# A Mamba scan with a routed feed-forward block behind it: which chunks' fronts run under the scan, in what pieces, and when the pads leave

**Trace summary.** How to read it: one execution, slowest core, us unless ns; L and a number is a source line. 1 busy time by engine, 2 the same in 40 slices (tenths; PEclk the granted TensorE clock), 3 DMA queues, 4 the chain that set the end, 5 groups by cost and what they waited for, 6 DMA issues and landing times.

```text
span 487.4 us, 8453 instructions
## 1 busy us (share of the span) xinstructions
PE 382.6 (79%) x2255; PEld 269.7 (55%) x2256; DVE 300.8 (62%) x836; ACT 242.8 (50%) x579; POOL 254.0 (52%) x256
## 2 busy tenths in 40 slices
PE   2889769999970699688877867867889399999950
PEld 2646669999970333122432432432367399899940
DVE  6768114444444697699999999999644125444424
ACT  4343125656550659866564565665443045556520
POOL 6578705445551204488656876986725024444540
PEclk9989969999995699799997998998999779999995
DMA  8612725767835000000000000000002617676708
GB/s 235 184 57 73 235 55 143 192 193 194 215 84 172 1 0 0 1 1 0 1 1 12 16 17 11 18 14 13 29 12 72 203 45 192 182 207 190 211 20 258
DMA packets 38914, 45.82 MB, mean 94 GB/s; under 512 B 6194, under 2 KB 23368, under 8 KB 38880
## 3 DMA queue, kind: packets, MB, share of 16 engines
q1 hardware_dynamic: 34192, 36.94, 27.4%
q0 software_dynamic: 4544, 8.47, 4.9%
q10 hardware_dynamic: 144, 0.00, 0.0%
HBM read 34.82 MB, written 11.49 MB: 95 GB/s over the span
## 4 chain that ended last, share of the span: by engine, by line
PE 37%; DVE 20%; POOL 12%; issue 11%; DMA 8%; ACT 7%; SPq 4%; DVEq 0%; POOLq 0%; ACTq 0%
PE bank L1238 13%; PE bank L1253 12%; POOL slots L454 7%; DVE place L1076 6%; POOL place L519 4%; DMA back<-slot_y,slot_x 3%; PE bank L1352 2%; DVE place L1050 2%; DVE stats L791 2%; DMA back_sb<-back 2%; PE bank L1230 2%; SPq L311 1%; ACT rows L554 1%; PE bank L1154 1%; ACT bank L745 1%
## 5 line engine op out<-in xcount | busy, mean ns | idle before, releaser
L617 ACT ACTIVATE place<-bank,place 128x128 f32<-128x128 f32 x312 | 89.0, 368 | 95.8 <-PE bank L1238 95.8
L472 POOL DMA_INDIRECT back<-slot_y,slot_x x78 | 76.6, 982 | 107.3 <-DVE slot_y L939 79.2
L519 POOL TENSOR_TENSOR place<-place 128x512 f32<-128x512 f32 x64 | 81.1, 1274 | 32.6 <-DVE place L1076 32.0
L1238 PE MATMUL bank<-place 128*128 128x128 f32 x624 | 85.9, 284 | 0.2 <-DVE place L927 0.2
L1253 PE MATMUL bank<-wproj,place 128*128 x624 | 84.0, 278 | 1.7 <-ACT place L617 0.9
L454 POOL DMA_INDIRECT slots<-rows,slot x64 | 66.7, 1043 | 32.8 <-DVE rows L887 17.7
L1076 DVE TENSOR_TENSOR_SCAN place<-bank,place 128x512 f32<-128x512 f32 x64 | 80.7, 1262 | 0.0
L1238 PEld LDWEIGHTS bank<-place 128*128 128x128 f32 x624 | 79.0, 199 | 0.9 <-DVE place L927 0.7
L1253 PEld LDWEIGHTS bank<-wproj,place 128*128 128x128 f32 x624 | 76.6, 194 | 3.1 <-issue 2.9
L1352 PE MATMUL bank<-place,ident 128*128 128x512 f32 x128 | 71.4, 641 | 5.2 <-POOL place L519 5.2
L745 ACT ACTIVATE bank<-back_sb,a_neg 128x512 f32<-128x512 f32 x64 | 44.1, 690 | 40.8 <-DVE place L1076 40.7
(11 more groups left out here) (147 smaller groups left out, 462.5 us busy)
## 6 DMA issues: line engine op xcount, KB each, us to landing
place<-in_L_ffn_Wfc_b_dram SPq DMA_DIRECT2D x78, 258.0 KB
slot_x<-slots SPq DMA_DIRECT2D x78, 65.0 KB
back_sb<-back SPq DMA_DIRECT2D x8, 512.0 KB, 6.0
back<-slot_y,slot_x POOLq DMA_INDIRECT x78, 3.3
slots<-pad_rows SPq DMA_DIRECT2D x16, 65.0 KB, 2.0
xres<-_attn_hidden_states_dram SPq DMA_DIRECT2D x4, 256.0 KB, 3.7
slots<-rows,slot POOLq DMA_INDIRECT x64, 2.4
out_dram<-xres SPq DMA_DIRECT2D x4, 256.0 KB, 2.4
```

Of the source, the lines that this page charges most:

```text
L472: pool.indirect_dma_start(out=back_dram[:, :], out_offset=bass.IndirectOffsetOnAxis(ap=slot_x[:, r, ID:ID + 1].bitcast(I32), axis=0), in_= ...
L519: pool.tensor_tensor(seen[:, s % 4, :], state[:, n, :], c_sb[:, s % 4, :], ALU.mult).then_inc(seen_ok, 1)
L617: ins = nc.scalar.activation(slot_h[:, r % NEAR, h, :], bank[FC_BANK[r % NEAR]][:, h * P:(h + 1) * P], ACT.Gelu_apprx_tanh, bias=slot_w[:, ...
L1238: ins = nc.tensor.matmul(bank[FC_BANK[r % NEAR]][:, h * P:(h + 1) * P], slot_w[:, r, h * P:(h + 1) * P], slot_xT[:, r % NEAR, :], start=Tr ...
```

**Starting point.**

- median of 3 runs (lowest, highest): 491.65 us (491.04, 494.61)
- the profiled execution: time, span: 489.21 us, 487.4 us
- granted TensorE clock, mean: 0.919 of full speed
- busy: PE, DVE, ACT, POOL: 382.6, 300.8, 242.8, 254.0 us
- scan (L1076) x64, drive (L1050) x64: 1,262 and 674 ns each
- idle of DVE ahead of L1050, mostly for TensorE's L1334: 9.2 us
- POOL multiplication with C (L519) x64, send (L454) x64: 1,274 and 1,043 ns each
- the last product of the scan's states (L1352) starts: 346.36 us
- the experts' first transpose (L1230) after it starts: 389.92 us

**Reference program.**

```
x = x + 0.5 * ffn(layernorm(x))        # x: 2048 rows x 128
x = x + mamba(layernorm(x))
x = x + 0.5 * ffn(layernorm(x))
# ffn: gelu(x Wfc_s + b) Wproj_s + b, and the two best of 8 experts (hidden 512)
#      by the logits x Wr, each times its gate
# mamba: per channel and state n (16 states):
#      h[t] = exp(delta[t] A[n]) h[t-1] + delta[t] u[t] B[t, n]
#      y[t] = sum_n h[t] C[t, n] + D u[t];  out = concat(y, z) W_out
```

**Change tried.** Only the fronts of chunks 0 and 1 run under the scan now, those of chunks 2 and 3 behind it. Each of the two is spread over 25 steps, counted by `at`, steps since the end of its chunk, with the choice and the slots cut into five and four pieces whose semaphores are waited for at the next piece. B has two PSUM banks and is spread two steps ahead; per step TensorE's order is B, the front's piece, the sum, C. The output product and the transpose of the front use the bank of the chunk's sum. The pads' places are computed with the last chunk's slots, and SyncE sends the pads when it has them, ahead of the plan.

```diff
@@ -320,11 +321,12 @@
         def known(i):
             return isinstance(i, int)
 
-        B_BANK, C_BANK, DECAY_BANK, SUM_BANK = 0, 1, (2, 3), (4, 5)
-        LATE_BANK, LATE_ROUTE_BANK = 6, 7
+        B_BANK, C_BANK, DECAY_BANK, SUM_BANK = (0, 1), 2, (3, 6), (4, 5)
+        LATE_ROUTE_BANK = 7
+        EARLY = 2
 
         def turn_bank(m, q):
-            return bank[LATE_BANK if m == 2 else q % 2]
+            return bank[SUM_BANK[q % 2] if m == 2 else q % 2]
 
         def route_bank(ph, q):
...
@@ -363,7 +365,7 @@
             def ffn(ph):
                 first_slots = planned(mybir.EngineType.SP, 1, E * REGION - P)
 
-                sp.wait_ge(plan_ok, ph + 1)
+                sp.wait_ge(pad_ok, ph + 1)
                 for e in range(E):
                     at = sp.value_load(pad_at[0:1, e:e + 1], min_val=0, max_val=E * REGION - P)
...
 
+                sp.wait_ge(plan_ok, ph + 1)
                 for r, first in enumerate(first_slots(0, SLOTS)):
                     weights(r, r, first)
...
@@ -503,12 +506,14 @@
                         add_ln((n + 3) // 4)
                     if c == 0 and n in (3, 7, 11):
                         times_u((n + 1) // 4)
-                    if c >= 1 and n == 4:
+                    if c in (1, 2) and n == 8:
                         inverse_deviation(2, c - 1)
-                    if c >= 1 and n in (11, 13, 15):
-                        send(1, c - 1, (n - 11) // 2)
-                    if c >= 2 and n in (1, 3, 5, 7, 9):
-                        send(1, c - 2, 3 + (n - 1) // 2)
+                    if c == 2 and n >= 10 and n % 2 == 0:
+                        send(1, 0, (n - 10) // 2)
+                    if c == 3 and n in (0, 2, 4, 6, 8):
+                        send(1, 0, 3 + n // 2)
+                    if c == 3 and n in (10, 12, 14):
+                        send(1, 1, (n - 10) // 2)
 
...
@@ -519,12 +524,16 @@
                     pool.tensor_tensor(seen[:, s % 4, :], state[:, n, :], c_sb[:, s % 4, :], ALU.mult).then_inc(seen_ok, 1)
 
                 scan_steps(read_out)
-                for j in range(3, 7):
-                    send(1, 2, j)
+                send(1, 1, 3)
+                inverse_deviation(2, 2)
+                send(1, 1, 4)
+                send(1, 1, 5)
                 inverse_deviation(2, 3)
-                send(1, 2, 7)
-                for j in range(TOPK * TPC):
-                    send(1, 3, j)
+                send(1, 1, 6)
+                send(1, 1, 7)
+                for q in (2, 3):
+                    for j in range(TOPK * TPC):
+                        send(1, q, j)
 
             for q in range(NCH):
...
@@ -721,21 +730,21 @@
                     act.wait_ge(summed, (c + 1) * STATES)
                     nc.scalar.activation(y[:, c * CH:(c + 1) * CH], bank[SUM_BANK[c % 2]][:, :], ACT.Copy).then_inc(y_ok, 1)
 
-                def late(q, n):
-                    if n == 3:
-                        copy_y(q)
-                    if n == 6:
+                def late(q, at):
+                    if at == 12:
                         apply(2, q)
-                    if n == 8:
+                    if at == 14:
                         turn(2, q)
-                    if n == 9:
+                    if at == 15:
                         second_rows(1, q)
-                    if n == 11:
+                    if at == 18:
                         tangent(1, q)
 
                 def decays(c, n, s):
-                    if c:
-                        late(c - 1, n)
+                    if c and n == 3:
+                        copy_y(c - 1)
+                    for q in range(EARLY):
+                        late(q, s - STATES * (q + 1))
                     if s >= 2:
                         act.wait_ge(scanned, s - 1)
                     else:
@@ -755,10 +764,16 @@
                 shared(1, 0, (0,))
                 copy_y(3)
                 act.wait_ge(seen_ok, STEPS)
-                shared(1, 0, (1, 2, 3))
+                shared(1, 0, (1,))
+                apply(2, 2)
+                shared(1, 0, (2,))
+                turn(2, 2)
+                shared(1, 0, (3,))
+                second_rows(1, 2)
+                apply(2, 3)
                 shared(1, 1, (0,))
-                apply(2, 3)
                 turn(2, 3)
+                tangent(1, 2)
                 shared(1, 1, (1,))
                 second_rows(1, 3)
...
@@ -842,58 +870,71 @@
 
             def routing(ph):
 
-                def choose(q):
+                def choose(q, parts=range(5)):
                     ts = chunk(q)
-                    dve.wait_ge(logits_ps, NCH * ph + q + 1)
-                    link(nc.vector.tensor_copy(logits[:, ts, :],
-                                               route_bank(ph, q)[:, 0:TPC * E].rearrange("p (t e) -> p t e", e=E)))
-
-
-                    for t in range(q * TPC, (q + 1) * TPC):
-                        ins = nc.vector.max(top[:, t, :], logits[:, t, :])
-                    link(ins)
-                    nc.vector.tensor_tensor(margin[:, ts], top[:, ts, 0], top[:, ts, 1], ALU.subtract).then_inc(margin_ok, 1)
-                    for t in range(q * TPC, (q + 1) * TPC):
-                        ins = nc.vector.max_index(top_i[:, t, :], top[:, t, :], logits[:, t, :])
-                    link(ins)
...
+                def place(q, parts=range(4)):
 
                     ts = chunk(q)
-                    if ph and q == 0:
-                        dve.wait_ge(sent, 16 * TOPK * TILES)
-                    dve.wait_ge(rank_ps, NCH * ph + q + 1)
-                    if q == NCH - 1:
-                        nc.vector.tensor_copy(count[:, :], route_bank(ph, q)[:, TPC * E:TPC * E + E])
-                    link(nc.vector.tensor_tensor(rank[:, ts, :], route_bank(ph, q)[:, 0:TPC * E].rearrange("p (t e) -> p t e", e=E),
-                                                 region0[:, :].unsqueeze(1).to_broadcast([P, TPC, E]), ALU.add))
-                    for k in range(TOPK):
-                        ins = nc.vector.tensor_tensor(hot_rank[:, ts, k, :], hot[:, ts, k, :], rank[:, ts, :], ALU.mult)
-                    link(ins)
-                    link(nc.vector.tensor_reduce(slot_f[:, ts, :], hot_rank[:, ts, :, :], AX_X, ALU.add))
...
             def make_plan(ph):
                 dve.wait_ge(slot_ok, NCH * (ph + 1))
 
-                link(nc.vector.tensor_tensor(pad_at_f[:, :], count[0:1, :], region0[0:1, :], ALU.add))
-                link(nc.vector.tensor_copy(pad_at[:, :], pad_at_f[:, :]))
...
@@ -1047,21 +1088,38 @@
                     if s >= 4:
                         dve.wait_ge(scanned, s - 3)
                     dve.wait_ge(b_ps, s + 1)
-                    nc.vector.tensor_tensor(drive[:, s % 4, :], du[:, c * CH:(c + 1) * CH], bank[B_BANK][:, :],
+                    nc.vector.tensor_tensor(drive[:, s % 4, :], du[:, c * CH:(c + 1) * CH], bank[B_BANK[s % 2]][:, :],
                                             ALU.mult).then_inc(driven, 1)
 
...
                 choose, place = routing(1)
 
-                def late(q, n):
-                    if n == 3:
+                def late(q, at):
+                    if at == 5:
                         add_mamba(q)
-                        sums(2, q)
-                    if n == 4:
+                    if at == 6:
+                        spread(2, q)
+                    if at == 7:
+                        gathered(2, q)
+                    if at == 9:
                         scale(2, q)
-                    if n == 8:
-                        choose(q)
-                    if n == 10:
-                        place(q)
+                    if at == 15:
+                        choose(q, (0,))
+                    if at == 16:
+                        choose(q, (1,))
+                    if at == 17:
+                        choose(q, (2,))
+                    if at == 18:
+                        choose(q, (3,))
+                    if at == 19:
+                        choose(q, (4,))
+                    if at == 21:
+                        place(q, (0,))
+                    if at == 22:
+                        place(q, (1,))
+                    if at == 23:
+                        place(q, (2,))
+                    if at == 24:
+                        place(q, (3,))
 
                 def scan(c, n, s):
                     if s + 1 < STEPS:
@@ -1086,15 +1144,20 @@
                 dve.wait_ge(exp_ok, NCH)
                 dve.wait_ge(ln_ok, NCH)
                 scan_steps(scan)
+                add_mamba(2)
+                sums(2, 2)
                 half_bias(1, 0)
+                scale(2, 2)
                 half_bias(1, 1)
-                half_bias(1, 2)
                 add_mamba(3)
                 sums(2, 3)
                 scale(2, 3)
+                choose(2)
+                place(2)
                 choose(3)
                 place(3)
                 make_plan(1)
+                half_bias(1, 2)
                 half_bias(1, 3)
 
```

(155 more changed lines are left out.)

**Effect.** Run time went down by 4.4%.

| | before | after |
|---|---|---|
| median (lowest, highest) | 491.35 us (488.68, 494.61) | 469.85 us (467.84, 470.93) |
| ratio of the times, 95% interval | | 0.9555 (0.9485 to 0.9625) |
| span of the profiled execution | 487.4 us | 467.0 us |
| first scan to last scan starts | 200.7 to 342.1: 141.4 us | 200.2 to 325.8: 125.6 us |
| last scan to the experts' first transpose | 47.8 us | 43.3 us |

The account below looks back on a forecast made before the run. VectorE was taken to set the pace in the scan. From 491.65 us, 10.5 us less in the scan and 4.5 us less in the tail gave 476.7, say 477.0 us, range 471.0 to 484.0.

Parts of the forecast that it names:

- VectorE sets the pace, 1.77 us a step: In the scan, undisturbed multiplications by B follow each other 1.77 us apart on VectorE, so sixteen states need 28.3 us.
- A chunk with a front takes 9.8 us more, mostly VectorE's own work; so one front out gives 9.5 us: In the scan, a chunk with a front takes 38.1 us; taking one of three fronts out saves about 9.5 us.
- The two fronts left get 1 us cheaper each by pieces and two B banks, and TensorE's order gives 1 us back: In the scan, the two remaining fronts save 1 us each; delays to C's copy and the decay cost 1 us.
- The page counts 9.2 us of waits ahead of the multiplications by B over the whole scan: In the scan, the part of a front's extra time that isn't VectorE's work is waiting, 9.2 us over the scan.
- Pieces help: In the scan, pieces with a scan between dependent ones, together with two B banks, save 1 us per remaining front.
- Broadcasting C last delays the decays: In the scan, a late GpSimd or output product delays C's copy and ScalarE's decay behind it, costing 1 us.
- The third front makes the plan come 2.5 us later behind the scan: Behind the scan, the third front's choose, place and route ahead of the last make the plan end some 2.5 us later.
- The early pads hide some 7 us, and the tail gains 4.5 us: Behind the scan, pads start about 7 us before the plan ends, hiding some 7 us; the tail gains 4.5 us.
- The limit that was named, the sends: In the tail, eight more sends of 1.04 us and a gap each end close to the new loads, capping the gain.
- The first feed-forward block gains nothing from early pads: In the first feed-forward part the sends, not the pads, come last, so nothing is gained.
- The way to a slower kernel: Decay waits of 0.15 us in all 64 scan steps and a tail 6 us longer give 493 us; chance of slower 0.04.

**Why the prediction was wrong.**

It forecast faster, which it is, but 477.0 us with a range down to 471.0; the time was 469.85 us. The main cause of the 21.5 us gained is the scan, which takes 125.6 us from its first start to its last and not 141.4; the stretch behind it gives 4.5 us more. In the scan two things of like size came together. VectorE, which sets the pace there, was busy 8.9 us less, mostly since one front (the second feed-forward block's work on a chunk) left the scan: with it moved and none of the other changes but the wider spacing of the fronts left, VectorE was busy 7.2 us less. And it was idle 0.8 us and not 7.8, mostly because a second PSUM bank for B took away its waits for TensorE to spread B: the changed kernel with one bank has 5.0 us of idle time again. The prediction gave nearly the whole scan gain to the first. It expected 15.0 us in all and 10.5 in the scan; the scan gave 5.3 us more than that.

- *VectorE sets the pace, 1.77 us a step.* Right. The step is the same in both kernels.
- *A chunk with a front takes 9.8 us more, mostly VectorE's own work; so one front out gives 9.5 us.* The reading of the chunk is right. But with the third front moved behind the scan, the other two spaced wider, one B bank, TensorE's old order and whole blocks, the scan got only 7.4 us shorter: VectorE's own work fell by 7.2 us and its idle time by 0.3. The waits for B stayed, 6.8 us where they had been 6.5.
- *The two fronts left get 1 us cheaper each by pieces and two B banks, and TensorE's order gives 1 us back.* This is the step that failed. It comes to 1 us, and the scan gained 8.4 us beyond the 7.4 just named. Most of that is the second bank. Taken alone out of the changed kernel it made the scan 5.3 us longer (474.08 us in all). Put alone into the kernel before it cut the scan by 4.2 us (486.41 us beside 491.98). The other 3.1 us came from the pieces and TensorE's new order together, measured with one bank (134.0 to 130.9 us); they were not separated there. With two banks neither shows: whole blocks alone, and the old order alone, leave the scan at 126.2 us, and so does a kernel with the changed kernel's own scan code.
- The terms don't add up in one way. With one B bank the front that left and the wider spacing are worth 7.4 us of scan. With two they are worth some 11 us, from 137.2 us (second bank alone in the kernel before) to 126.2 us (the changed kernel with the pads behind the plan); these two also differ in the pieces and the order. The wider spacing was not tried by itself.
- *The page counts 9.2 us of waits ahead of the multiplications by B over the whole scan.* Some 2.8 of them stand ahead of the first scan, so 6.5 us were there to be had. The prediction took them for a part of the fronts, and never looked at the first chunk, under which no front runs. There one wait alone was 2.24 us, at a granted clock of 0.50, and with two banks the chunk fell from 30.8 to 28.1 us.
- *Pieces help.* In the changed kernel they don't. With whole blocks on VectorE it took 469.19 us. Two fronts still cost most of the 15.0 us by which the scan exceeds the 110.6 us of its undisturbed steps.
- *Broadcasting C last delays the decays.* VectorE waited for a decay once, for 0.3 us; with the old order the kernel took 468.87 us.
- *The third front makes the plan come 2.5 us later behind the scan.* It came 1.1 us later, 28.3 us behind the last scan's start and not 27.2. Before, VectorE had waited there 3.4 us for the output product and 3.5 us for the logits; the third front's work now runs in such gaps.
- *The early pads hide some 7 us, and the tail gains 4.5 us.* The tail, from the last scan's start to the experts' first transpose, gained 4.5 us, 47.8 to 43.3, but that the number fits is luck. The pads left 5.9 us ahead of the plan, not 7, and gave 5.6 us: with the pads put back behind the plan that stretch is 5.6 us longer and the kernel takes 476.59 us. The later plan cost 1.1 us and not 2.5. The two errors cancel. The limit that was named, the sends, is there: the slot loads wait 2.0 us for the last send to land.
- *The first feed-forward block gains nothing from early pads.* None shows. The scan's start is at 200.7 us before and 200.2 us after, and it lies anywhere from 198.9 to 202.2 us in the six other kernels.
- *The way to a slower kernel*, a wait for decays in every step and sends that stretch the tail, did not happen.

**What to carry to other kernels.**

Idle time of the engine that sets the pace is a term of its own: look at it in a stretch that the change's main part doesn't touch before booking it under that part. A second buffer for a product made one step ahead pays when the engine that makes it has other work in its queue, even if its mean load is well under one: here TensorE was busy 112 of the scan's 141 us, and the buffer took 4.2 to 5.3 us off. And what two changes are worth depends on which is counted first. Moving a front out of the scan gave 7.4 us with one bank for B, hardly more than the 7.2 us of VectorE's work that went, and some 11 us with two; so an estimate needs the waits and the work as separate terms.

**What the runs showed of the hardware.**

- A VectorE instruction of a few elements can last as long as GpSimd's beside it. In the changed kernel, beside GpSimd's multiplication with C:

```profile
280.52 1.26 POOL L524 TENSOR_TENSOR place<-place 128x512 f32<-128x512 f32 x1 [0.78 <-DVE place L1134]
280.61 1.27 DVE L930 TENSOR_SCALAR rows<-gate 128x4 f32<-128x4 f32 x2
...
310.52 0.19 DVE L921 TENSOR_REDUCE slot_f<-hot_rank 128x8 f32<-128x64 f32 x1
310.75 1.23 DVE L922 CAST slot<-slot_f 128x8 int32<-128x8 f32 x1
```

Two scalings of four elements take 1.27 us here, and 0.24 us behind the scan. A cast of eight elements took 1.22 and 1.23 us beside GpSimd's multiplication and 0.17 us behind the scan. The reduction at 310.52 us, which lies wholly beside two such multiplications (from 309.35 us, 2.60 us long), took 0.19 us, and 0.22 us behind the scan. The multiplication by B, which reads PSUM, took 0.65 to 0.69 us in all 64 steps. The Trainium skill, "SBUF — State Buffer", "Who interferes with whom", says that VectorE's copies, casts and scalings can enter two-port modes that contend with GpSimd for a shared port pair, and that whichever issues first has the pair "for the whole instruction", while a reduction never contends on trn2. The traces agree, with 1.22 us beside 0.17 us for the cast, which began 0.06 us behind GpSimd's instruction and ended with it, and with 0.19 us for the reduction.

- A send of 128 rows (65 KB) took much longer to land while weights were being loaded. In the kernel before, where pads and no weights moved beside them, the sends behind the scan landed 2.3 us after their issue (median of eight). In the changed kernel the chain of waits has, for the last one, beside eight loads of 258 KB that had begun 3.5 us earlier:

```profile
361.80 5.21 DMA slots<-rows,slot
```

With one B bank it was 4.86 us, and with whole blocks on VectorE 5.26 us, at the same place. By an estimate from these rows, up to 2 us (the slot loads' wait for this send) of what the early pads gained are lost to the weights that now move at the same time; that the weights are the cause is read from the overlap and was not tried.
